# Moving a prefetch on the transfer queue, and the places of small matmuls between larger ones, in a perceiver kernel

## The chip, the cores and the metric

The kernel runs on one core of one Trainium2 chip. The metric is device time in microseconds (us) of one execution. Engines: TensorE (PE; PEld is its weight load), VectorE (DVE), ScalarE (ACT), GpSimd (POOL), SyncE (SP), which issues every DMA of this kernel from one queue (SPq in the profile).

## What is computed

128 tokens `x` of width 256 pass six residual blocks. The change touches the first, a cross attention to a context of 12,544 rows of width 192, with 16 heads of width 16:

```python
q = (x @ Wq + bq).reshape(B, N, NUM_HEADS, HEAD_DIM)
k = (y @ Wk + bk).reshape(B, M, NUM_HEADS, HEAD_DIM)
v = (y @ Wv + bv).reshape(B, M, NUM_HEADS, HEAD_DIM)
scores = jnp.einsum('bnhd,bmhd->bhnm', q, k) * scale
attn = jax.nn.softmax(scores, axis=-1)
out = jnp.einsum('bhnm,bmhd->bnhd', attn, v).reshape(B, N, IMAGE_DIM)
h = jax.nn.relu(out @ W1 + b1)
return h @ W2 + b2
...
x = x + _L0_xattn_ref(_layernorm(x, axis=-1), ctx_768, ...)
```

After it come self attention, an 8-expert block, a second cross attention to the same context (heads of width 64), a masked attention and a second 8-expert block.

## The kernel before, in words

**First pass (about 45 to 212 us).** The context is cut into 14 chunks (`NCH`) of 7 tiles of 128 rows. In each set c the engines take 16 "turns" in a fixed order: keys1, two maxima, ab, values, lo, two maxima, values, two maxima, values, keys0, two maxima, values (`ORDER0`, L266). PSUM is cut into four slots of two banks and turn i uses slot i % 4, so TensorE enters a turn only when the slot's earlier user has been read out (`turn_left`, L353). The `ab` turn transposes chunk c+1. On ScalarE that turn first casts chunk c+3 to half precision (`cast_chunk`, L1389, its copy is L1393), and only then copies the transposed part out of PSUM (L1439). The second pair of maxima uses the slot of `ab`: TensorE waits there for the copy of L1439.

A raw chunk (672 KB) lies in one of three buffers. `load_chunk(c)` (L540) waits until chunk c-3 has been cast and split, and then loads. The cast of chunk c waits for it. All transfers of the pass stand in one order on SP: the stores of the keys of each chunk (`store_keys`, L546; L551 and L553), the store of the values (`store_values`, L576, two DMAs at L579; the second waits for the fourth value copy of its chunk, which is the last turn of a set), from c = 4 three loads of values (`load_values0`, L587) and from c = 7 three loads of "late" keys (`load_late`, L574). An issue that waits holds all later ones.

**Group 0 (221 to 380 us).** Heads 0 to 7 are attended in 49 pairs of tiles. A tile is scored by four matmuls of 256 columns (`score0`), its exponential is taken by ScalarE (L1383), and a pair of tiles is weighed by 32 small matmuls one pair later (`weigh0`). Between them TensorE computes the scores of heads 8 to 15 in half precision, only to find their maxima: 154 "late" units (`score_late`, L1018), 11 for each chunk: whole, half, whole, half and so on five times, and a sixth half. A whole unit (W below) is two matmuls of 448 columns into banks 4 and 5 and is reduced by L1716 on VectorE; a half (H) is one matmul into bank 7, reduced by L1719. Each kind has one place in PSUM, so a W waits until the last W is reduced, and an H for the last H. `late_upto(p, place)` says how many units are done by a place of pair p: three places for each pair, ahead of the first score, ahead of the second, and ahead of the weighing. After the last unit VectorE makes the shift that group 1 needs.

**Group 1 (380 to 480 us)** is the same for heads 8 to 15, without late units.

Matmuls of all kinds are recorded at one line, L861, since they share the helper `mm`.

Of the kernel before, what the change touches and what calls it, by code (L numbers as in the profile page):

```python
# [13 lines left out]
P = 128  # L14
# [19 lines left out]
def bc(ap, axis, shape):  # L34
    return ap.unsqueeze(axis).to_broadcast(shape)
# [6 lines left out]
def perceiver_kernel(nc, d, out):  # L42
# [8 lines left out]
    NCH = NT // CH  # L51
# [9 lines left out]
    with ExitStack() as ctx:  # L61
        def sb(name, shape, dt):
            return ctx.enter_context(nc.sbuf_tensor(name, shape, dt))

        def sem(name):
            return ctx.enter_context(nc.semaphore(name))
# [27 lines left out]
        ident = sb("ident", [P, P], F32)  # L94
# [8 lines left out]
        ps = ctx.enter_context(nc.psum_tensor("ps", [P, 8, 512], F32))  # L103
# [6 lines left out]
        def dram(name, shape, dt=F16):  # L110
# [33 lines left out]
        max_scored, max_reduced, max_copied, max_merged, maxima_made, shift_made, shift_turned, rows_made = (  # L144
            sem(n) for n in ("max_scored", "max_reduced", "max_copied", "max_merged", "maxima_made", "shift_made",
                             "shift_turned", "rows_made"))
# [40 lines left out]
        L0, L1 = XA(), XA()  # L187
# [70 lines left out]
        shift_hi, shift_pair = small[:, 176:184].bitcast(F16), small[:, 144:176]  # L258
# [125 lines left out]
        O0_BANK, T0_BANK = 6, 7  # L384
        PAIRS0 = NT // 2
# [8 lines left out]
        def late_units():  # L394

            units = []
            for c in range(NCH):
                whole = [(c, G0 + h, None) for h in range(WHOLE)]
                halves = [(c, G0 + WHOLE + h, k) for h in range(HALVES) for k in range(2)]
                for a, b in zip(whole, halves):  # L400
                    units += [a, b]
                units += halves[WHOLE:]
            return units

        LATE = late_units()
# [9 lines left out]
            g, c = n // NCH, n % NCH  # L415
            return g * PAIRS0 + -(-(c + 1) * CH // 2)

        LATE_PLACES = 3

        def late_upto(p, place):  # L420

            return min(-(-len(LATE) * (LATE_PLACES * p + place + 1) // (LATE_PLACES * (PAIRS0 - 2))), len(LATE))

        def bank0(g, t):

# [102 lines left out]
        def sync(sp):  # L528
# [11 lines left out]
            def load_chunk(c):  # L540
                if c >= 3:
                    sp.wait_ge(ctx_hi_cast, c - 2)
                    sp.wait_ge(ctx_split, c - 2)
                sp.dma_start(ctx32[c % 3], ctx_dram[:, c * CW:(c + 1) * CW]).then_inc(ld_ctx[c % 3], 16)

            def store_keys(L, b):  # L546
                c, i = L.blocks[b]
                n = L.k0 + b
                rows, ks = slice(i * P, (i + 1) * P), slice(c * CLEN, (c + 1) * CLEN)
                sp.wait_ge(keys_hi, n + 1)  # L550
                sp.dma_start(L.dram[0][rows, ks], k_part(L, b, 0)).then_inc(st_hi[n % 3], 16)  # L551
                sp.wait_ge(keys_low, n + 1)
                sp.dma_start(L.dram[1][rows, ks], k_part(L, b, 1)).then_inc(st_low[n % 3], 16)  # L553
# [22 lines left out]
            def store_values(c):  # L576
                for u, own in enumerate((slice(0, 4 * VT0), slice(4 * VT0, VROW))):
                    sp.wait_ge(values0_out, 4 * c + 2 * u + 2)
                    sp.dma_start(values_dram[c, :, :, own], v_out[:, :, own]).then_inc(st_val[u], 16)  # L579
# [38 lines left out]
            load_chunk(1)  # L618
            load_split(ld_wv, L0.wv, d["L0_xattn_Wv"])
            load_chunk(2)  # L620
            load_chunk(3)
            for c in range(NCH):
                for i in range(L0.nI):
                    store_keys(L0, c * L0.nI + i)
                if c + 4 < NCH:
                    load_chunk(c + 4)
                if c:
                    store_values(c - 1)
                if c in (4, 5, 6):
                    load_values0(c - 4)  # L630
                if c in (7, 8, 9):
                    if c == 7:
                        sp.wait_ge(q_projected, 2)
                        sp.wait_ge(wv_made, 1)
                    load_late(c - 7)
# [223 lines left out]
        def tensor(pe):  # L859
            def mm(out_, lhsT, rhs, start, stop, **kw):  # L860
                return pe.matmul(out_, lhsT, rhs, start=start, stop=stop, **kw)  # L861

            def run_on(bank, n):

                for _ in range(n):
                    mm(ps[:, bank, :], ident16[:, :], bc(ident16[:, :], 1, [P, 4, P]), True, True)
# [120 lines left out]
            def score0(g, t):  # L987
                i, n = g * NT + t, g * NCH + t // CH
                bank = bank0(g, t)
                if g and t == 2:  # L990
                    pe.wait_ge(late_reduced, len(LATE))
                elif i >= 2:
                    pe.wait_ge(exped, i - 1 if g == 0 or t < 2 else i - 2)
                if t % CH == 0:
                    pe.wait_ge(ld_group[n % 4], 48 * (n // 4 + 1))
                own = slice(t % CH * P, (t % CH + 1) * P)
                for s in range(4):
                    ins = mm(ps[:, bank + s // 2, s % 2 * 256:(s % 2 + 1) * 256], KW0[n % 4][:, s, own],
                             q_one[:, (4 * g + s) * 256:(4 * g + s + 1) * 256], True, True)
                ins.then_inc(scored, 1)  # L1000

            def weigh0(g, t):
                i, n = g * NT + t, g * NCH + t // CH
                pe.wait_ge(exped, i + 1)
                if t % CH == 0:
                    pe.wait_ge(ld_val[n % 3], 16 * (n // 3 + 1))

                for k in range(2):
                    for r in range(4):
                        h = 4 * k + r  # L1010
                        v0 = t % CH * VT0 + h * VW0
                        ins = mm(ps[32 * r:32 * (r + 1), O0_BANK, (2 * g + k) * P:(2 * g + k + 1) * P],
                                 v_in[n % 3][:, v0:v0 + 32], p_whole[i % 4][:, h * P:(h + 1) * P],
                                 i == 0 and k == 0, t == NT - 1, skip_group_check=True)
                if t % 2:
                    ins.then_inc(weighed, 1)

            def score_late(j):  # L1018

                c, h, half = LATE[j]  # L1020
                if before := late_before(j):
                    pe.wait_ge(late_reduced, before)
                if j % LATE_PER_CHUNK == 0:
                    pe.wait_ge(ld_late[c % 3], 16 * (c // 3 + 1))
                for k in (0, 1) if half is None else (half,):
                    ins = mm(ps[:, 4 + k if half is None else T0_BANK, 0:MAXC], q_max[:, h * P:(h + 1) * P],
                             late_keys[c % 3][:, k * MAXC:(k + 1) * MAXC], True, True)
                ins.then_inc(late_scored, 1)

            def attend0():  # L1030
                first_pass(L0)
                pe.wait_ge(keys_const, 1)
                pe.wait_ge(q_placed, 1)
                done = 0
                for p in range(PAIRS0 + 1):
                    for place in range(LATE_PLACES):
                        while done < late_upto(p, place):
                            score_late(done)
                            done += 1
                        if place < 2 and p < PAIRS0:  # L1040
                            if p == place == 0:
                                run_on(0, 5)
                                pe.wait_ge(rows_made, 1)
                            score0(0, 2 * p + place)
                    if p:
                        weigh0(0, 2 * p - 2)
                        weigh0(0, 2 * p - 1)
                pe.wait_ge(shift_made, 2)
                mm(ps[L0.shift_rows, T0_BANK, 0:P], shift_pair, ident[:, :], True, True).then_inc(shift_turned, 1)
                pe.wait_ge(rows_made, 2)  # L1050
                for p in range(PAIRS0 + 1):
                    if p < PAIRS0:
                        score0(1, 2 * p)
                        score0(1, 2 * p + 1)
                    if p:
                        weigh0(1, 2 * p - 2)
                        weigh0(1, 2 * p - 1)
                pe.wait_ge(outT_made, 1)
                for k in range(4):
                    ins = pe.transpose(ps[:, T0_BANK, k * P:(k + 1) * P], att[:, 512 + k * P:512 + (k + 1) * P],  # L1060
                                       ident[:, :])
                ins.then_inc(outT_turned, 1)
# [1013 lines left out]
```

## Time and profile before

| | |
|---|---|
| median of three runs | 1465.37 us (1461.13 to 1466.96) |
| the profiled execution | 1466.96 us, span 1465.2 us, so 1.8 us outside the span |
| PE busy | 1365.2 us (93%) |
| DVE busy | 1110.8 us (76%) |
| ACT busy | 1071.5 us (73%) |
| granted TensorE clock | 0.994 of full speed on average |

The profile comes from one execution. A busy share is an average over very different stages, so the stages have to be looked at one by one. The end of a matmul in the records is modelled and overlaps the next one: the distance from start to start tells what TensorE spends. A bracket at the end of a row of the timeline is the idle time of that engine just before and what ended it.

### The profile page before, as it was taken

The numbers are of one execution on the slowest core, as the hardware profiler recorded it, in microseconds if no ns is written. First come the engines' busy times: TensorE is split into PE (matmuls) and PEld (weight loads), VectorE is DVE, ScalarE is ACT, GpSimd is POOL, SyncE is SP. The second block draws the span as 40 slices with busy tenths as digits, with TensorE's granted clock in tenths as the row PEclk, the third lists the DMA queues.
The fourth block names the chain that finished last, engine by engine and source line by source line (L and its number), as shares of the span: only waits on it lengthen the run. The fifth ranks groups of instructions, "written<-read, shape, count | busy, mean of one in ns | idle before, by whom it ended". The sixth has DMA issues, their size and how long they took to land.

```text
span 1465.2 us, 37841 instructions
## 1 busy us (share of the span) xinstructions
PE 1365.2 (93%) x15595; PEld 898.9 (61%) x15595; DVE 1110.8 (76%) x1609; ACT 1071.5 (73%) x1590; POOL 198.3 (14%) x196
## 2 busy tenths in 40 slices
PE   5888888999999899999999989999999999999989
PEld 2444455555677596333333347777777777777768
DVE  5767768887200576999999998888888888888864
ACT  4667655555899365888888878888888787888841
POOL 6423210000000004100000000000000004332640
PEclk9999999999999999999999999999999999999999
DMA  4556458455564664456655557777777689878920
GB/s 142 182 196 228 174 171 207 118 118 135 140 165 113 230 231 157 183 189 214 221 194 189 189 135 151 152 151 145 146 143 145 117 173 192 170 167 173 219 81 5
DMA packets 137138, 240.00 MB, mean 164 GB/s; under 512 B 10413, under 2 KB 120711, under 8 KB 136967
## 3 DMA queue, kind: packets, MB, share of 16 engines
q1 hardware_dynamic: 136966, 237.58, 61.5%
q8 instruction: 125, 2.05, 0.6%
q14 instruction: 47, 0.38, 0.1%
HBM read 159.30 MB, written 78.23 MB: 162 GB/s over the span
## 4 chain that ended last, share of the span: by engine, by line
PE 80%; DVE 11%; issue 3%; ACT 3%; POOL 1%; SPq 0%; DMA 0%; POOLq 0%; DVEq 0%; ACTq 0%
PE ps L861 79%; DVE W L1716 2%; DVE W L1633 2%; ACT W L1407 2%; DVE W L1603 1%; DVE p L1603 1%; DVE q_all L1603 1%; DVE W L1719 1%; DMA W<-in_ctx_dram 0%; ACT ps L1383 0%; PE ps L900 0%; DVE v L1603 0%; DVE v L1783 0%; DVE q_all L1936 0%; ACT W L1422 0%
## 5 line engine op out<-in xcount | busy, mean ns | idle before, releaser
L1383 ACT ACTIVATE p<-ps 128x512 f16<-128x512 f32 (+1 forms) x490 | 330.1, 683 | 107.2 <-PE ps L861 105.8
L1603 DVE TENSOR_TENSOR p<-ps,p 128x512 f16<-128x512 f32 (+1 forms) x467 | 350.8, 752 | 64.3 <-ACT ps L1383 61.4
L861 PEld LDWEIGHTS ps<-q_all,W 128*128 128x128 f16 (+1 forms) x3544 | 230.8, 99 | 73.8 <-DVE p L1603 8.6
L861 PE MATMUL ps<-q_all,W 128*128 128x128 f16 (+2 forms) x3544 | 266.0, 226 | 10.5 <-DVE p L1603 7.5
L1383 ACT ACTIVATE ps<-ps 128x512 f32<-128x512 f32 x392 | 235.8, 601 | 0.0
L861 PE MATMUL ps<-v,p 128*128 128x130 f16 x3136 | 169.8, 207 | 7.4 <-DVE p L1603 2.7
L861 PE MATMUL ps<-wv,ctxT_a_hi 128*128 128x512 f16 (+1 forms) x588 | 156.0, 347 | 12.8 <-DVE W L1633 10.0
L861 PEld LDWEIGHTS ps<-v,p 128*128 128x128 f16 x3136 | 147.6, 97 | 14.3 <-issue 4.8
L1603 DVE TENSOR_TENSOR v<-ps,v 128x512 f16<-128x512 f32 x196 | 135.5, 691 | 19.3 <-ACT v L1480 7.1
L861 PE MATMUL ps<-W,q_all 64*128 64x448 f16 (+2 forms) x620 | 126.1, 355 | 17.9 <-DVE W L1719 5.9
L861 PE MATMUL ps<-wv,ctxT_b 128*128 128x512 f16 (+1 forms) x504 | 136.9, 340 | 0.0
L861 PE MATMUL ps<-ctxT_a_hi,q_all 128*128 128x512 f16 x448 | 122.5, 355 | 3.1 <-DVE p L1603 2.5
L1383 ACT ACTIVATE W<-ps 128x1024 f32<-128x1024 f32 x98 | 95.3, 1023 | 32.0 <-PE ps L861 30.8
L861 PE MATMUL ps<-ctxT_b,q_all 128*128 128x512 f16 (+1 forms) x456 | 116.6, 357 | 0.0
L1422 ACT CAST W<-ps 128x1344 f16<-128x1344 f32 (+1 forms) x81 | 102.5, 1265 | 2.6 <-PE ps L861 2.5
L861 PE MATMUL ps<-wv,ctxT_a_lo 128*128 128x512 f16 (+1 forms) x294 | 101.8, 346 | 0.0
L1716 DVE TENSOR_REDUCE W<-ps 128x1 f32<-128x896 f32 x70 | 76.4, 1091 | 18.2 <-PE ps L861 15.5
L1409 ACT CAST p<-ps 128x896 f16<-128x896 f32 x75 | 68.0, 906 | 29.8 <-PE ps L861 29.8
L861 PE MATMUL ps<-ctxT_a_lo,q_all 128*128 128x512 f16 (+2 forms) x284 | 86.3, 336 | 0.8 <-DVE q_all L1603 0.8
L861 PEld LDWEIGHTS ps<-ctxT_a_hi,q_all 128*128 128x128 f16 x448 | 34.7, 97 | 71.1 <-issue 35.8
L1480 ACT CAST v<-ps 128x512 f16<-128x512 f32 x98 | 57.6, 588 | 27.9 <-PE ps L861 27.3
L1791 DVE COPY att<-ps 128x512 f32<-128x512 f32 x1 | 0.7, 692 | 97.8 <-PE ps L861 97.8
(281 smaller groups left out, 2088.6 us busy)
## 6 DMA issues: line engine op xcount, KB each, us to landing
W<-keys_hi SPq DMA_DIRECT2D x54, 896.0 KB, 8.1
W<-keys_low SPq DMA_DIRECT2D x27, 896.0 KB, 11.7
keys_hi<-p SPq DMA_DIRECT2D x75, 224.0 KB, 1.9
keys_low<-p SPq DMA_DIRECT2D x75, 224.0 KB, 1.9
keys_hi<-W SPq DMA_DIRECT2D x65, 224.0 KB, 2.1
keys_low<-W SPq DMA_DIRECT2D x65, 224.0 KB, 1.9
W<-values SPq DMA_DIRECT2D x28, 484.0 KB, 4.2
W<-in_L_ffn_W_dram SPq DMA_DIRECT2D x10, 1024.0 KB, 10.5
```

Of the source, the lines that this page charges most:

```text
L861: return pe.matmul(out_, lhsT, rhs, start=start, stop=stop, **kw)
L1383: return act.activation(out_, in_, ACT.Exp, scale=scale)
L1407: ins = act.activation(dst, src, ACT.Identity, bias=bk_scaled[:, i:i + 1])
L1409: ins = act.copy(dst, src)
L1422: act.copy(dst.rearrange("p (n k) -> p n k", n=banks), src).then_inc(max_copied, 1)
L1480: act.copy(v_tile(i)[:, :, 0:L1.dh], v_bank(i).rearrange("p (h c) -> p h c", h=8)).then_inc(values_hi_act, 1)
L1603: return dve.tensor_tensor(out_, a, b, op)
L1633: ins = dve.scalar_tensor_tensor(out=low, in0=src, scalar=bk_scaled[:, i:i + 1], in1=hi, op0=ALU.add, op1=ALU.subtract)
L1716: ins = dve.tensor_reduce(late_whole[:, h - G0, c:c + 1], ps[:, 4:6, 0:MAXC], AX.XY, ALU.max)
L1719: ins = dve.tensor_reduce(late_halves[:, h - G0 - WHOLE, k:k + 1], ps[:, T0_BANK, 0:MAXC], AX.X, ALU.max)
L1791: dve.tensor_copy(att[:, 512:1024], ps[:, O0_BANK, :]).then_inc(outT_made, 1)
```

## The change

In `sync`, `load_chunk(3)` is no longer issued ahead of the loop, and the load of chunk c+3 moves to the head of iteration c, ahead of the stores of that chunk's keys. It was behind them (as chunk c+4 of the iteration before). In `attend0`, the late units of group 0 have two places for each pair where they had three: behind both scores of the pair, and behind the weighing. `late_upto` becomes an expression in the loop, both groups share one loop, and in pair 0 the warming matmuls (`run_on(0, 5)`), the wait for `rows_made` and the scores come ahead of the first late units.

```diff
-        LATE_PLACES = 3
-
-        def late_upto(p, place):
-
-            return min(-(-len(LATE) * (LATE_PLACES * p + place + 1) // (LATE_PLACES * (PAIRS0 - 2))), len(LATE))
+        LATE_SPREAD = 2 * (PAIRS0 - 2)
...
             load_chunk(2)
-            load_chunk(3)
             for c in range(NCH):
+                if c + 3 < NCH:
+                    load_chunk(c + 3)
                 for i in range(L0.nI):
                     store_keys(L0, c * L0.nI + i)
-                if c + 4 < NCH:
-                    load_chunk(c + 4)
                 if c:
                     store_values(c - 1)
...
-                for p in range(PAIRS0 + 1):
-                    for place in range(LATE_PLACES):
-                        while done < late_upto(p, place):
-                            score_late(done)
-                            done += 1
-                        if place < 2 and p < PAIRS0:
-                            if p == place == 0:
-                                run_on(0, 5)
-                                pe.wait_ge(rows_made, 1)
-                            score0(0, 2 * p + place)
-                    if p:
-                        weigh0(0, 2 * p - 2)
-                        weigh0(0, 2 * p - 1)
-                pe.wait_ge(shift_made, 2)
-                mm(ps[L0.shift_rows, T0_BANK, 0:P], shift_pair, ident[:, :], True, True).then_inc(shift_turned, 1)
-                pe.wait_ge(rows_made, 2)
-                for p in range(PAIRS0 + 1):
-                    if p < PAIRS0:
-                        score0(1, 2 * p)
-                        score0(1, 2 * p + 1)
-                    if p:
-                        weigh0(1, 2 * p - 2)
-                        weigh0(1, 2 * p - 1)
+                for g in range(2):
+                    for p in range(PAIRS0 + 1):
+                        if p < PAIRS0:
+                            if p == 0:
+                                if g:
+
+                                    pe.wait_ge(shift_made, 2)
+                                    mm(ps[L0.shift_rows, T0_BANK, 0:P], shift_pair, ident[:, :], True,
+                                       True).then_inc(shift_turned, 1)
+                                else:
+                                    run_on(0, 5)
+                                pe.wait_ge(rows_made, g + 1)
+                            score0(g, 2 * p)
+                            score0(g, 2 * p + 1)
+                        for place in range(2):
+                            if g == 0:
+                                upto = min(-(-len(LATE) * (2 * p + place + 1) // LATE_SPREAD), len(LATE))
+                                while done < upto:
+                                    score_late(done)
+                                    done += 1
+                            if p and place == 0:
+                                weigh0(g, 2 * p - 2)
+                                weigh0(g, 2 * p - 1)
```

## Rows read from the trace of the kernel before

**Rows 1.** Busy time by stretch: first pass, group 0, group 1 (us, busy and instructions, clock, DMA)

```profile
51.00:187.00 136.00, 113.46 (x990) 66.41 (x990) 98.11 (x121) 91.77 (x120) 39.87 (x63) 1.00 0.57 198
221.50:372.00 150.50, 138.18 (x2028) 87.96 (x2029) 122.03 (x153) 90.20 (x92) 0.00 (x0) 1.00 0.56 140
384.00:474.00 90.00, 90.00 (x1824) 68.52 (x1820) 0.00 (x0) 87.87 (x93) 0.00 (x0) 1.00 0.58 144
```

**Rows 2.** Timeline of ScalarE: the casts of chunks 5 and 13 (start, us, what)

```profile
55.59 1.32 ACT L1393 CAST stage<-W 128x1344 f16<-128x1344 f32 x1
...
164.31 1.32 ACT L1393 CAST stage<-W 128x1344 f16<-128x1344 f32 x1
```

**Rows 3.** Chain that ended last, in order of time, inside one set

```profile
98.57 0.07 issue
98.65 5.29 PE ps L861 x38
```

**Rows 4.** Timeline of the same set, all engines

```profile
96.36 1.32 ACT L1393 CAST stage<-W 128x1344 f16<-128x1344 f32 x1
...
97.31 0.41 SPq L544 DMA_DIRECT2D W<-in_ctx_dram  x1
...
97.57 0.92 ACT L1439 COPY ctxT_a_hi<-ps 128x896 f16<-128x896 f16 x1
```

**Rows 5.** Timeline of SP's queue just ahead of it

```profile
92.47 0.52 SPq L579 DMA_DIRECT2D values<-q_all  x1
93.09 0.55 SPq L587 DMA_DIRECT2D W<-values  x1
```

**Rows 6.** Issue to landing, each queried by line: L544, L587, L574

```profile
DMA to landing us min/median/max: 4.2/4.6/6.1
...
DMA to landing us min/median/max: 4.5/4.6/4.6
...
DMA to landing us min/median/max: 3.2/3.3/4.5
```

**Rows 7.** DMA rate from 85 to 98.6 us, in 40 slices

```profile
GB/s 395 311 79 158 364 364 379 348 95 0 122 371 390 384 365 7 0 0 0 0 0 0 0 0 0 195 394 394 200 266 91 228 228 239 401 379 390 401 411 401
```

**Rows 8.** Timeline of TensorE in group 0: weigh, H, score, W

```profile
308.29 1.08 PE L861 MATMUL ps<-W 128*32 128x128 f32 x32
...
309.30 0.36 PE L861 MATMUL ps<-W,q_all 128*128 128x448 f16 x1
...
309.50 0.60 PE L861 MATMUL ps<-q_all,W 128*128 128x256 f16 x4
...
309.94 0.54 PE L861 MATMUL ps<-W,q_all 128*128 128x448 f16 x2
```

**Rows 9.** All reductions of whole late units (ns min/median/max, first to last start)

```profile
L1716 DVE TENSOR_REDUCE W<-ps x70: 1080/1091/1093, 221.7 to 371.7; 128x1 f32<-128x896 f32 x70
```

**Rows 10.** Timeline of VectorE: five whole reductions in a row

```profile
248.53 1.09 DVE L1716 TENSOR_REDUCE W<-ps 128x1 f32<-128x896 f32 x1 [0.19 <-PE ps L861]
...
250.65 1.09 DVE L1716 TENSOR_REDUCE W<-ps 128x1 f32<-128x896 f32 x1 [0.50 <-PE ps L861]
...
254.22 1.09 DVE L1716 TENSOR_REDUCE W<-ps 128x1 f32<-128x896 f32 x1 [0.87 <-PE ps L861]
...
255.96 1.09 DVE L1716 TENSOR_REDUCE W<-ps 128x1 f32<-128x896 f32 x1
...
257.80 1.09 DVE L1716 TENSOR_REDUCE W<-ps 128x1 f32<-128x896 f32 x1 [0.22 <-PE ps L861]
```

**Rows 11.** Timeline of TensorE, early: two of its longer pauses

```profile
22.50 0.61 PE L861 MATMUL ps<-ctxT_a_hi,wv 128*128 128x512 f16 x2 [1.80 <-DVE q_all L1603]
...
30.68 0.62 PE L861 MATMUL ps<-W,q_all 64*128 64x448 f16 x4 [2.28 <-DVE ctxT_b L1655]
```

**Rows 12.** Busy time by stretch around the later pause

```profile
25.00:30.00 5.00, 2.01 (x32) 1.16 (x29) 4.41 (x5) 4.28 (x5) 4.63 (x7) 1.00 0.60 177
30.00:35.00 5.00, 4.32 (x18) 1.47 (x18) 2.39 (x3) 1.10 (x2) 4.53 (x8) 0.66 0.14 56
```

## The prediction

> **What bounds the kernel now.** I read the busy time by stretch first. In the first pass TensorE is busy 113.5 of 136 us, in group 0 138.2 of 150.5 us and in group 1 all of the 90 us, at full clock [rows 1]. Group 1 keeps its order under the change, so only the first two stretches can move. Then I read the chain that ended last. In the first pass it comes, in each set, from the `lo` transposes to the second pair of maxima at 98.65 us and stays 5.29 us on TensorE without a pause [rows 3]. The sets follow each other at (164.31 - 55.59) / 8 = 13.59 us [rows 2], so whatever delays that pair delays the set and all behind it. Last I read the timeline around this point. ScalarE casts a chunk at 96.36 and then copies the transposed chunk from 97.57 to 98.49 [rows 4]. TensorE's earlier work ends at 98.57 [rows 3], so ScalarE has about 0.1 us to spare ahead of the pair. In group 0 the reader is to see that neither TensorE nor VectorE is full: the late units and their reductions wait for each other.
>
> **The moved load: where it goes.** Before, the load at 97.31 is for the cast one set later, at 96.36 + 13.59 = 109.95: it has 12.6 us to land, and needs 4.2 to 6.1 [rows 4, 6]. After the change it stands behind the second value store of the set before its cast. That store waits for the last turn of a set and is issued at 92.47; the next issue follows 0.62 us later, at 93.09, and one more 0.60 us later [rows 5]. The cast wants the data at 96.36, 3.89 us after the store's issue.
>
> Which loads: chunks 3 and 4 keep their place, since iteration 0 has no value store. Chunks 5 to 13, nine loads, move behind a value store; chunks 8 to 10 also behind a load of values (484 KB), chunks 11 to 13 behind a load of late keys (224 KB). The loads therefore go out 0.62 us after the store (chunks 5 to 7) or 1.22 us (8 to 13).
>
> How late: the trace has no such load directly behind a value store, so its landing is bounded by its own rows, 4.2 and 6.1 us [rows 6].
> - Chunks 5 to 7: I take the median 4.6, as only the value store stands ahead, issued 0.6 us earlier. 0.62 + 4.6 - 3.89 - 0.1 to spare = 1.2 us.
> - Chunks 8 to 10: a load of values issued at 93.09 lands 4.6 later [rows 6], at 97.7; 672 KB more at the 400 GB/s of the last slices [rows 7] take 1.7, so 99.4, which is 5.7 after its own issue. 1.22 + 5.7 - 3.99 = 2.9 us.
> - Chunks 11 to 13: a third of the size stands ahead (3.3 to land), so 3.3 + 1.7 - 0.6 = 4.4, near the median; I take 4.6. 1.22 + 4.6 - 3.99 = 1.8 us.
>
> Together 3 x (1.2 + 2.9 + 1.8) = 18 us. With every landing at 4.2 it is 3 x (0.8 + 1.4 + 1.4) = 11, with every one at 6.1 3 x (2.7 + 3.3 + 3.3) = 28. The delay is paid in full in each set: cast, copy, pair of maxima, 5.29 us of full TensorE, last value copy, value store and next load are one loop. What is queued behind the load on SP is the two key stores, 0.4 us later; they have two sets before their buffer is wanted, so nothing. What is queued behind the cast on ScalarE is the copy of the transposed chunk and a value copy; that is the price above. GpSimd splits the chunk after the cast, with more than a set to spare: nothing.
>
> The Trainium skill (DMA: Bandwidth & Descriptors, Anatomy of one DMA, SWDGE path) fits a transfer as 2.0 us and its bytes at 436 GB/s, which would be 3.6 us for this load and an estimate of some 6 us for the nine. The trace's shortest is 4.2 for the same load [rows 6], so the row decides.
>
> **The late units.** From start to start, TensorE spends 1.01 us on a weighing, 0.20 on an H and 0.44 on a score [rows 8], and so about 0.4 on a W, which is two of H's matmuls. I counted from the two formulas what lies between one W and the next; there are 69 such steps, 150.0 us in all [rows 9]. In the kernel before they are:
> - 23 with one H and at most two scores: 1.74 us each. This is the loop of one W place: matmuls, reduction, release (254.22 to 255.96) [rows 10].
> - 4 with an H and a weighing: 1.84 (255.96 to 257.80) [rows 10].
> - 29 with an H, a weighing and a score: 2.12 (248.53 to 250.65) [rows 10].
> - 13 with two H in a row: up to 3.57 (250.65 to 254.22) [rows 10], together the rest, 150.0 - 40.0 - 7.4 - 61.5 = 41.1.
>
> After the change: 23 with one H and at most two scores (1.74), 21 with an H and a weighing (1.84), 12 with an H, a weighing and two scores, 13 with two H. The twelve are not in the trace: 2.12 + 0.44 = 2.55, bounded by 2.12 (the second score hidden) and 2.12 + 0.60 (the whole record of a score). The thirteen: the second H waits for the first one's reduction, which stands behind the W's, until about 2.26 us after the W (3.57 less the H's 0.20, the weighing's 1.01 and 0.1 to switch), or later if the first H is later; then comes a weighing or two scores. That gives 3.6 for eight of them, 3.3 for one, and 2.6 to 2.9 for four, together 43; the bounds are 41 (as now) and 47 (all at 3.6). Sum 40.0 + 38.6 + 30.6 + 43.1 = 152.3, so +2.3.
>
> At the ends: the first W comes behind the two scores of pair 0 and not ahead of them, +0.3. Behind the last W now stand a score, H, score, H and the weighing, 3.57; after it H, weighing, H, 2.45: -1.1. The shift of group 1 has pairs 47 and 48 and the last weighing as its cover, about 5 us against the 1.1 us of small steps; uncovered it would cost those 1.1. Sum +1.5, between 2.3 - 5.2 - 2 - 0.8 = -6 and 2.3 + 1.9 + 4 - 0.8 = +7; fewer places with more units each save nothing, because each kind still has one place.
>
> Scores back to back need both score banks free. ScalarE takes 1.94 us for a pair's exponentials and is busy 90.2 of 150.5 us [rows 1], so they are: nothing.
>
> **Sum.** 1467.0 (the profiled execution, 1465.2 and 1.8 around it) + 18 + 1.5 = 1486.5. That execution is 1.6 us over the median of 1465.4, by which it is 1484.9. I say 1487, since the value load ahead of chunks 8 to 10 could also slow the pass a little more.
>
> **Rivals.**
> 1. The clock falls in the new pauses. After a pause of 2.28 us TensorE's clock was 0.66 on average over five us [rows 11, 12]: of its two levels, 2.4 GHz for 1.6 us and 1.2 GHz for 3.4. After one of 1.80 us it was 1.00 from 25 to 30 us [rows 11, 12]. The new pauses are 1.2 us in three sets, 1.8 in three and 2.9 in three. Each fall costs at most half of 3.4, 1.7 us, in a stretch that TensorE fills. Three falls: +5, 1492; six: +10, 1497. Against it: TensorE is busier ahead of the new pauses than it was ahead of 30.68. The Trainium skill (TensorE: Matmul & The Clock Gate, HAM oscillation) tells of a kernel whose clock falls at each wait for a DMA; by it this rival's time would be the forecast.
> 2. The queue is fuller than I take it and all nine loads land like the slowest, 6.1: 1467 + 28 + 1.5 = 1496.5.
> 3. Not slower: ScalarE does not wait, because with the queue otherwise empty the load lands in time. It must land within 3.3 us for chunks 5 to 7 and 2.7 for 8 to 13. Then only the late units remain: 1468.5. For it speaks that nothing moved for 3 us ahead of the value store [rows 7]; against it the 4.2 of the fastest of fourteen [rows 6].
> 4. The late units cost or gain at their bounds, -6 or +7, with the loads as forecast: 1479 or 1492.
>
> **Chances.** Forecast 0.50, clock 0.20, fuller queue 0.12, late units at a bound 0.12, not slower 0.06. 0.5% is 7.3 us, which is about what a measurement of this kernel can tell from no change. Slower by more holds all but the third rival: 0.93; within 0.5% 0.05; faster 0.02, for which the third rival and a gain of the late units would have to meet. The range takes the low bounds without the third rival, 1467 + 11 - 2 = 1476, and reaches to the clock and the fuller queue, 1500.
>
> **What would show it.** In the profile after, the first pass should show ScalarE's L1393 waiting for the DMA of the context nine times, 1.2 to 2.9 us each, and the casts 14.8 to 16.5 us apart in place of 13.59, most from chunk 8 to 10. L544 should be issued 0.6 or 1.2 us behind the second L579. L1716 should run from first to last in 152, not 150 us, with steps of 2.55 where there are two scores and a weighing. Group 1 should take its 90 us. I am wrong if the casts stay at 13.59, if the clock falls between 55 and 180 us, or if exponentials begin to hold up the scores.

## The result, and the profile after

The changed kernel takes 1510.84 us (median of four runs, 1508.62 to 1515.91) against 1463.36 us for the kernel before (four runs, 1461.13 to 1466.96). The ratio is 1.033, with a 95% interval of 1.029 to 1.037: 47 us slower. I forecast 1487 us, 22 slower, in a range of 1476 to 1500. The direction was right; the size was less than half of it, and the time lies outside the range.

The busy time by stretch, with the same columns as in [rows 1]: the first pass with its nine late sets, group 0 from the first to the last reduction of a whole unit, and group 1.

```profile
52.00:230.00 178.00, 126.68 (x964) 70.06 (x962) 94.87 (x118) 90.15 (x115) 35.68 (x63) 0.88 0.46 152
269.00:419.90 150.90, 140.28 (x2029) 87.94 (x2028) 121.27 (x151) 89.04 (x93) 0.00 (x0) 1.00 0.55 139
431.50:521.50 90.00, 90.00 (x1825) 68.46 (x1816) 0.00 (x0) 87.87 (x92) 0.00 (x0) 1.00 0.58 145
```

Group 1 fills TensorE as before, and group 0 takes 151.0 us from its first to its last whole reduction where it took 150.0. In the first pass TensorE's granted clock is 0.88, where it was 1.00, and TensorE is busy 71% of the time where it was 83%. Nearly all of the loss is there: the first whole late unit is reduced at 269.1 us where it was at 221.7 [rows 9], 47.4 us later. The two spans differ by 44.4 us only, since the stages behind group 1 are some 3 us longer in the profile before, which is the slowest of its four executions.

ScalarE's casts of chunks 5 to 13 in the timeline after (the line is L1388 now); the bracket is ScalarE's idle time before the cast. These answer to [rows 2]:

```profile
56.86 1.31 ACT L1388 CAST stage<-W 128x1344 f16<-128x1344 f32 x1 [1.82 <-DMA W<-in_ctx_dram]
74.59 1.31 ACT L1388 CAST stage<-W 128x1344 f16<-128x1344 f32 x1 [4.10 <-DMA W<-in_ctx_dram]
93.07 1.31 ACT L1388 CAST stage<-W 128x1344 f16<-128x1344 f32 x1 [2.28 <-DMA W<-in_ctx_dram]
112.06 1.31 ACT L1388 CAST stage<-W 128x1344 f16<-128x1344 f32 x1 [3.78 <-DMA W<-in_ctx_dram]
132.38 1.31 ACT L1388 CAST stage<-W 128x1344 f16<-128x1344 f32 x1 [4.09 <-DMA W<-in_ctx_dram]
152.82 1.31 ACT L1388 CAST stage<-W 128x1344 f16<-128x1344 f32 x1 [4.13 <-DMA W<-in_ctx_dram]
172.17 1.31 ACT L1388 CAST stage<-W 128x1344 f16<-128x1344 f32 x1 [3.02 <-DMA W<-in_ctx_dram]
190.88 1.31 ACT L1388 CAST stage<-W 128x1344 f16<-128x1344 f32 x1 [3.50 <-DMA W<-in_ctx_dram]
210.00 1.31 ACT L1388 CAST stage<-W 128x1344 f16<-128x1344 f32 x1 [3.04 <-DMA W<-in_ctx_dram]
```

All nine wait for their chunk, 29.8 us together. Here and below, such a row gives start, duration and what ran. The distances between them are 17.7 to 20.4 us where they were 13.59. A wait alone does not explain a distance: from 112.06 to 132.38 it is 20.32, of which 13.59 is the old set and 4.09 the wait; 2.64 are left. The chain that ended last, around the cast of chunk 8, in order of time (start, us, what), with [rows 3] as its counterpart:

```profile
103.86 0.40 ACT q_all L1426
...
104.27 0.52 SPq L575
...
104.89 0.55 SPq L583
...
105.54 6.49 DMA W<-in_ctx_dram
...
113.27 0.91 ACT ctxT_a_hi L1434
114.18 0.09 issue
114.27 7.87 PE ps L856 x36
```

This is the loop that the prediction drew: last value copy, value store, load of values, load of the chunk, cast and copy, TensorE. But the load took 6.49 us and not 5.7, and the stretch of TensorE behind it takes 7.87 us and not 5.29. The busy time of that stretch shows why:

```profile
114.27:122.20 7.93, 7.93 (x42) 3.96 (x42) 3.43 (x4) 3.39 (x6) 3.19 (x6) 0.64 0.19 72
```

The clock there is 0.64 on average: of its two levels, the 1.2 GHz one held for some 70% of it. By set, from cast to cast:

```profile
56.86:74.59 17.73, 11.63 (x105) 6.75 (x101) 10.89 (x15) 9.38 (x12) 3.97 (x7) 1.00 0.55 184
74.59:93.07 18.48, 13.91 (x99) 7.53 (x99) 9.16 (x11) 9.47 (x13) 3.97 (x7) 0.82 0.36 118
93.07:112.06 18.99, 12.92 (x99) 7.14 (x99) 10.42 (x14) 9.48 (x13) 3.96 (x7) 0.91 0.49 156
112.06:132.38 20.32, 13.95 (x99) 7.53 (x99) 9.86 (x12) 9.47 (x13) 3.96 (x7) 0.83 0.49 159
```

Each is to be read with the wait of the cast at its start, and "left over" is the distance less 13.59 us and less the wait of the cast at its end. Behind 1.82 us the clock is 1.00 and nothing is left over (17.73 - 13.59 - 4.10 = 0.04). Behind 2.28 it is 0.91 and 1.6 us are left over. Behind 4.10 and 3.78 it is 0.82 and 0.83, and 2.6 are left over. The other sets agree: 0.83 and 2.7 left behind 4.09, 0.82 and 2.7 behind 4.13, 0.91 and 1.6 behind 3.02, 0.82 and 2.5 behind 3.50. With 1.4 for the last, the time from its cast to its last value store against that of the kernel before, it is 17.9 us. 29.8 + 17.9 = 47.7, close to the 47.4 us by which group 0 begins later.

### The profile page after: what moved, and what is told of

Read it like the earlier page. It is cut to its first block, busy times and chain, and to the rows that moved or that the text cites. A ratio compares the mean times of both kernels' runs of the same rounds, so it can differ in the third digit from the quotient of the medians.

```text
span 1509.6 us, 37841 instructions
## 1 busy us (share of the span) xinstructions
PE 1383.9 (92%) x15595; PEld 904.0 (60%) x15595; DVE 1109.6 (74%) x1609; ACT 1071.6 (71%) x1590; POOL 195.2 (13%) x196
## 4 chain that ended last, share of the span: by engine, by line
PE 78%; DVE 9%; issue 5%; DMA 4%; ACT 3%; SPq 1%; POOL 0%; POOLq 0%; ACTq 0%; DVEq 0%
PE ps L856 78%; DMA W<-in_ctx_dram 4%; DVE W L1711 2%; DVE W L1598 1%; DVE p L1598 1%; DVE q_all L1598 1%; DVE W L1714 1%; ACT W L1402 1%; ACT ctxT_a_hi L1434 1%; DVE W L1628 1%; ACT ps L1378 0%; SPq L575 0%; DVE q_all L1931 0%; ACT p L1378 0%; DVE v L1598 0%
## 5 line engine op out<-in xcount | busy, mean ns | idle before, releaser
L856 PE MATMUL ps<-q_all,W 128*128 128x128 f16 (+2 forms) x3544 | 262.4, 226 | 10.3 <-DVE p L1598 5.2
L856 PE MATMUL ps<-wv,ctxT_a_hi 128*128 128x512 f16 (+1 forms) x588 | 160.7, 357 | 11.8 <-DVE W L1628 10.9
L856 PE MATMUL ps<-wv,ctxT_b 128*128 128x512 f16 (+1 forms) x504 | 141.9, 351 | 0.0
L856 PE MATMUL ps<-wv,ctxT_a_lo 128*128 128x512 f16 (+1 forms) x294 | 104.9, 357 | 0.0
L856 PEld LDWEIGHTS ps<-W,q_all 64*128 64x128 f16 (+2 forms) x620 | 37.9, 100 | 91.5 <-issue 45.9
L1664 DVE TENSOR_REDUCE small<-ps 128x1 f32<-128x896 f32 x56 | 60.8, 1085 | 40.9 <-PE ps L856 40.9
```

Source lines behind the costliest of these rows:

```text
L1664: ins = dve.tensor_reduce(mpart[:, among(L, h), n:n + 1], ps[:, 2 * pair:2 * pair + 2, 0:MAXC], AX.XY, ALU.max)
```

## The experiments

**1. Each half of the change alone.** First the transfer queue alone, in the kernel before:

```diff
-            load_chunk(3)
             for c in range(NCH):
+                if c + 3 < NCH:
+                    load_chunk(c + 3)
                 for i in range(L0.nI):
                     store_keys(L0, c * L0.nI + i)
-                if c + 4 < NCH:
-                    load_chunk(c + 4)
```

> The kernel before with only the order of the transfer queue changed (the load of a context chunk behind the value store); the late units keep three places. Theory A, by the trace after: the loads hold nearly all of the +47 us, 30 us as the wait of ScalarE for the chunk and 15 us as work of TensorE at half clock behind each wait: 1463 + 44 = 1507 us, casts 17.7 to 20.4 us apart. Rival B: the two halves of the change work on each other (the late units suffer from what the first pass leaves), and the loads alone cost the 20 us of the prediction: 1483.

Measured: 1507.72 us, ratio 1.030 (1.028 to 1.032), +44 us. Nine casts wait 29.1 us together and lie 17.8 to 20.7 us apart.

Then the late units alone: the changed kernel with the old order of the queue, which is the diff above turned round.

> The changed kernel with the transfer queue of the kernel before; only the places of the late units differ. Theory A: 69 steps between whole reductions sum to about 151 instead of 150 us, ends -1: 1463 + 0 to 2 us. Rival B: fewer places cost 5 us or more: 1468 or more.

Measured: 1464.33 us, ratio 1.0005 (0.9996 to 1.0013). The two halves add up: 44 + 1 against 47, within the spread of the runs. Theory A holds in both; the loads are nearly the whole of the loss.

**2. Keep TensorE busy while it waits.** Loads only, and in the nine late sets 14 multiplications of the identity, where TensorE waits for the copy of the transposed chunk:

```diff
                 slot = PAIR[L.n][i]
+                if L is L0 and kind == "max" and i and BEFORE[0][i] is not None and TURNS[0][BEFORE[0][i]][0] == "ab":
+                    if 5 <= TURNS[0][BEFORE[0][i]][1] + 2 < NCH:
+                        run_on(2 * PAIR[0][i - 1], 14)
                 for left in turn_left(L, BEFORE[L.n][i]):
                     pe.wait_ge(*left)
```

> As the loads-only kernel, but in the nine sets with a late load TensorE multiplies 14 times 512 columns of the identity (3 us at 2.4 GHz) into a bank that is free, just where it would stand still waiting for the copy of the transposed chunk. Theory A (the clock falls because TensorE stands still): granted clock 1.00 from 55 to 230 us, the 37 or 38 matmuls behind the wait take 5.3 us again and not 8, the total falls by 10 to 15 us against loads only, to about 1493 to 1497. Rival B (the longer stretch behind the wait is due to something else, such as the busy transfer engines or other engines that are late): no gain or a loss, 1507 or more.

Measured: 1496.65 us, ratio 1.023 (1.021 to 1.025). That is 11 us faster than loads only, with more work in it, and inside Theory A's range. (The two profiled executions lie 16 us apart: that of loads only is its slowest, this one its fastest.) The busy time of the same stretch, and the chain of this kernel around chunk 8:

```profile
52.00:230.00 178.00, 150.59 (x1211) 83.75 (x1208) 105.36 (x132) 100.59 (x130) 41.40 (x66) 1.00 0.50 166
```

```profile
101.33 6.84 DMA W<-in_ctx_dram
...
109.42 0.91 ACT ctxT_a_hi L1441
110.33 0.05 issue
110.37 5.29 PE ps L860 x38
```

This load is no faster (6.84 us), but the clock stays at 1.00 and the stretch behind the wait is back at 5.29 us. So TensorE's pause is what halves the clock, and not the fuller queue or another engine. The nine waits sum to 27.3 us in place of 29.1, because chunk 6 lands in 5.1 us here and in 7.5 in loads only; nearly all the rest of the gain is clock. From cast to cast, less 13.59 us and the wait, nothing is left over in five of eight sets and 0.3 us in one; in two the 3 us of filling outlast a short wait by 1.1 us, which is one reason why it does not give back all of the 18.

**3. Where on the queue the load becomes late.** The load of chunk c+5 between the two halves of the value store of chunk c:

```diff
             load_chunk(2)
             load_chunk(3)
+            load_chunk(4)
             for c in range(NCH):
                 for i in range(L0.nI):
                     store_keys(L0, c * L0.nI + i)
-                if c + 4 < NCH:
-                    load_chunk(c + 4)
...
                 for u, own in enumerate((slice(0, 4 * VT0), slice(4 * VT0, VROW))):
+                    if u == 1 and c + 5 < NCH:
+                        load_chunk(c + 5)
                     sp.wait_ge(values0_out, 4 * c + 2 * u + 2)
```

> The kernel before, with the load of chunk c+5 issued between the two halves of the value store of chunk c: behind the first half (early in the set), ahead of the second half, which waits for the last turn of the set. Theory A (what makes the load late is the wait of the second value store, for the last turn of the set): the load goes out about 5 us earlier than in the changed kernel, has some 9 us to land, and the time is that of the kernel before, 1463 +- 3. Rival B (any place behind a value store puts the load too deep into the queue of transfers): casts still wait, 1475 or more.

Measured: 1464.83 us, ratio 1.0007 (0.9995 to 1.0019). The timeline of its SP queue:

```profile
86.24 0.52 SPq L581 DMA_DIRECT2D values<-q_all  x1
86.86 0.55 SPq L544 DMA_DIRECT2D W<-in_ctx_dram  x1
91.25 0.52 SPq L581 DMA_DIRECT2D values<-q_all  x1
```

The load stands behind one value store here too, and costs nothing: it goes out 4.4 us ahead of the second one. So it is not enough to stand behind a value store; the load has to stand behind the wait of the second half, for the last turn of the set, to become late. How much of the 44 us that wait alone costs, and how much what is issued behind it, is the next experiment.

**4. What makes the landing long.** Three kernels around the same place. In the first, the two lines of the last diff stand behind the `wait_ge` instead of ahead of it, so the load goes out at the moment when the second store would.

> As the kernel with the load between the halves of the value store, but the load goes out behind the wait for the last turn of the set and ahead of the second half itself. Against loads only it leaves 0.6 us later-issued transfers out of its way in sets 5 to 7, 1.2 us in the others, and nothing stands ahead of it among the transfers. Theory A (the landing is long because of what stands ahead on the transfer engines): landing 4.2 to 4.6 us, so ScalarE waits 0.3 to 0.8 us in each of nine sets and the clock stays up: 1463 + 3 to 8 = 1466 to 1471. Rival B (the landing is long because of the transfers issued behind the load): landing stays at 5.5 to 7, waits of 1.5 to 3 us, clock falls in some: 1480 or more.

Measured: 1470.58 us, ratio 1.0048 (1.0033 to 1.0063). Two of its nine casts:

```profile
98.09 1.31 ACT L1394 CAST stage<-W 128x1344 f16<-128x1344 f32 x1 [0.47 <-DMA W<-in_ctx_dram]
112.34 1.31 ACT L1394 CAST stage<-W 128x1344 f16<-128x1344 f32 x1 [0.62 <-DMA W<-in_ctx_dram]
```

Its nine loads land in 4.5 to 5.2 us, though the second value store (424 KB) goes out 0.4 us behind each and the key stores from 1 us behind. The nine waits are 6.4 us together, the clock stays up, and the whole costs 7 us, in Theory A's range. So the wait of the second half by itself costs 7 of the 44 us; the other 37 come with what stands between that wait and the load.

In the second, the load goes out directly behind the value store, ahead of the load of values or of late keys (the edit against the kernel before):

```diff
             for c in range(NCH):
+                if c == 1:
+                    load_chunk(4)
                 for i in range(L0.nI):
                     store_keys(L0, c * L0.nI + i)
-                if c + 4 < NCH:
-                    load_chunk(c + 4)
                 if c:
                     store_values(c - 1)
+                    if c + 4 < NCH:
+                        load_chunk(c + 4)
                 if c in (4, 5, 6):
                     load_values0(c - 4)
```

> Loads only, but the load of the chunk goes out directly behind the value store, ahead of the load of values (chunks 8 to 10) and of late keys (chunks 11 to 13). Theory A: 0.6 us earlier in six sets and less ahead of it, so waits of about 2 to 2.5 us there in place of 3.0 to 4.3; the clock still falls behind most of them: 1508 - 5 to 10 = 1498 to 1503. Rival B (the transfer behind the load slows it as much as the one ahead did): gain of only 6 x 0.6 = 4 us or less, 1504.

Measured: 1495.90 us, ratio 1.022 (1.021 to 1.024), 12 us less than loads only, more than the 5 to 10 that I expected. The waits sum to 22.3 in place of 29.1 us.

In the third, loads only, the key stores that follow are held until the load has landed:

```diff
                 if c + 3 < NCH:
                     load_chunk(c + 3)
+                    if c >= 2:
+                        sp.wait_ge(ld_ctx[c % 3], 16 * ((c + 3) // 3 + 1))
```

> Loads only, but the key stores that follow the load on the queue are issued once it has landed (nine sets). Theory A (what is ahead and how fast a load moves sets the landing): landing within 0.3 us of loads only (5.2, 7.5, 5.6, then 6.5 to 6.8 and about 5.8), time 1508 +- 3. Rival B (the load shares the transfer engines with the key stores issued behind it): landing falls by 1 us or more to 4.3 to 5.5, the time by 10 to 15, to 1493 to 1498.

Measured: 1493.47 us, ratio 1.020 (1.015 to 1.024), 14 us less than loads only, in Rival B's range. Its four executions lie unusually far apart, from 1486.6 to 1500.3, but all below the fastest of loads only, 1503.9. The waits sum to 20.8 us in the profiled one, of 1496.4 us. From the load's issue to the cast, as a mean over the nine sets, it takes:

| kernel | issue to cast | sum of the waits | clock, 52 to 230 us |
|---|---|---|---|
| changed kernel | 6.3 us | 29.8 us | 0.88 |
| loads only | 6.2 | 29.1 | 0.88 |
| ahead of the other loads | 5.9 | 22.3 | 0.93 |
| key stores held back | 5.3 | 20.8 | 0.92 |
| load ahead of the second value store | 4.7 | 6.4 | 1.00 |

So what is ahead of the load and what is behind it both go with a longer landing. Holding back the four key stores of a set, issued 0.5 to 3.8 us behind the load in loads only, takes 0.9 us off it, a little less than Rival B said; Theory A of the third kernel, that only what stands ahead counts, has fallen. But in the last row of the table stores are issued behind the load as well, and with nothing new ahead the load takes 4.7 us. So the 0.9 us is shown for loads with a value store ahead of them, in six sets also another load, and not for loads without. That transfers share engines would explain both; no run here shows how.

**5. The cast behind the copy.** Loads only, and on ScalarE:

```diff
-                        if n + 2 < NCH:
-                            cast_chunk(n + 2)
                         act.wait_ge(ab_turned, n + 1)
                         act.copy(ctxT_a_hi[:, n * CLEN:(n + 1) * CLEN],
                                  ps[:, i % 4 * 2, :].bitcast(F16)[:, 0:CLEN]).then_inc(hi_out, 1)
+                        if n + 2 < NCH:
+                            cast_chunk(n + 2)
```

> Loads only, with the cast of the chunk placed behind the copy of the transposed chunk on ScalarE, so that the copy which TensorE awaits is no longer behind the wait for the load. Theory A (ScalarE runs in order, so the wait only moves on by one turn: TensorE gets its pair of maxima and is then held by the next copies of ScalarE, the value copy and the copied maxima): gain 0.4 to 1 us in each of nine sets, 1508 - 4 to 9 = 1499 to 1504. Rival B (only the copy of the transposed chunk is what holds TensorE): the waits vanish, 1470 or less.

Measured: 1497.47 us, ratio 1.023 (1.020 to 1.025), 10 us less than loads only, slightly past Theory A's range of 4 to 9. The list of waits of the first pass has a new line:

```profile
PEld ps L860 <- ACT q_all L1430: 24.7, 11, 3.7
```

TensorE gets its pair of maxima and then stands for ScalarE's value copy, the next one behind the wait (us in total, times, longest). The clock is 0.94 from 52 to 230 us. The wait has moved on to the copies behind the cast, and Rival B falls.

The same edit in the kernel before:

> The kernel before, with the cast of the next chunk placed behind the copy of the transposed chunk on ScalarE. Theory A (in the steady sets TensorE comes to that copy at the same moment as the copy ends, 98.57 against 98.49 us, so nothing is to be gained; the later copies of ScalarE come 0 to 1.3 us later): within 3 us of the kernel before, either way. Rival B (the copy is what holds the second pair of maxima also in the kernel before): gain of 5 us or more over fourteen sets.

Measured: 1465.10 us, ratio 1.0002 (0.9991 to 1.0014). Nothing is held there without a late load.

**6. The early falls of the clock.** The kernel before has falls of its own ahead of the steady sets. A kernel with fillings in two of its pauses, from which I expected up to 2 x 1.7 us, gave no result: the one ahead of 30.68 us [rows 11, 12] would write a bank that VectorE still reads there. The next pause, ahead of the first value products, was filled alone:

```diff
             def values0(c, u, slot):
+                if c == u == 0:
+                    run_on(2 * slot, 8)
                 pe.wait_ge(wv_made, 1)
```

> The kernel before, with 8 filling matmuls of 512 columns ahead of the first value products, where TensorE pauses from 39.1 to 41.1 us and then runs 3.4 us at half clock. Theory A (the pause halves the clock): clock 1.00 from 40 to 45 us and up to 1.7 us gained, 1462 to 1463.5 against 1464. Rival B (something else sets the pace there, or the clock falls all the same): no difference.

Measured: 1465.09 us, ratio 1.0002 (0.9991 to 1.0013), so no gain. In its profile the clock from 40 to 45 us is 1.00, where it was 0.66 in that of before. But it is also 1.00 in the profiles of nine of the ten other kernels, which do not fill this pause. The three rows are the kernel before, this one, and the one with the load between the halves:

```profile
40.00:45.00 5.00, 3.90 (x24) 2.47 (x25) 2.09 (x5) 1.66 (x4) 4.68 (x10) 0.66 0.59 185
...
40.00:45.00 5.00, 4.76 (x50) 2.96 (x48) 3.60 (x6) 3.26 (x5) 4.29 (x9) 1.00 0.70 236
...
40.00:45.00 5.00, 4.67 (x56) 3.34 (x56) 4.88 (x7) 4.45 (x7) 3.67 (x8) 1.00 0.34 126
```

So this run does not show that the filling kept the clock up; in this early stage the falls lie elsewhere from one profile to the next (here the clock is 0.86 from 25 to 40 us, and 0.89 in the profile before). Why nothing is gained stays open too. The cast of chunk 5 starts at 55.62 us in this profile and at 55.59 in that of before [rows 2], although TensorE came to this stretch 1.6 us later (its matmuls of 30.68 stand at 32.27). In the profile before it is GpSimd that releases TensorE at 41.09, which may be what sets the pace there. No kernel of this study beats the kernel before.

## Why the prediction was wrong, step by step

- **What bounds the stages, and the loop of a set: right.** All nine moved loads and no other are waited for, by the cast of L1388, and the chain passes through the points that were named. That nothing in the set hides the delay was right too: what is left over in a set is 0.04 us where the clock stays up.
- **The issue times: right.** 0.62 and 1.22 us behind the second value store in [rows 5], and 0.62 (104.27 to 104.89) and 1.27 us (to 105.54) after.
- **The landing: the term that was mis-sized.** I took 4.6, 5.7 and 4.6 us for the three groups of chunks. In the profile after, it was 5.2, 7.5 and 5.6; 6.5, 6.8 and 6.8; 5.7, 6.2 and 5.8. The sum is 29.8 us of waits for 18 forecast. Three things failed in the step. I let a load move at the 400 GB/s of the last slices of [rows 7], in which by the order of the queue key stores move; in the slices where the value load should move the same row has 91 to 266 GB/s. I counted only what stands ahead of the load: experiment 4 puts 0.9 us of it on the key stores behind it. And I took the landings of [rows 6] as one spread, though what stands ahead of them differs. These are the landings of the loads issued at 97.31, 110.90 and 124.48, the three that have a load of values 4.2 us ahead of them on the queue:

```profile
DMA to landing us min/median/max: 6.0/6.0/6.0
...
DMA to landing us min/median/max: 6.1/6.1/6.1
...
DMA to landing us min/median/max: 5.8/5.8/5.8
```

  Of the other five issued from 56 to 152 us, four land in 4.2 to 4.6 us and one in 5.4. So chunks 8 to 10, with a load of values only 0.65 us ahead, should not have been put at 5.7, below rows with more room, and 6.1 us was no upper bound: the nine landed in up to 7.5. Why chunk 6 takes 7.5 us in three kernels (changed, loads only, ahead of the other loads) and 5.1 to 6.3 in the other four kernels with a late load stays open.
- **The clock: the rival that I should have put into the sum.** I gave it 0.20 and at most 1.7 us for each of up to six sets. It came in eight of nine sets, at 1.4 to 2.7 us each, 17.9 us in all. By the clocks of these sets, five of the falls last about twice the 3.4 us that [rows 12] show (0.82 over 18.48 us is 6.7 us at half clock). The rival was priced with pauses of 1.2 to 2.9 us; they were 1.8 to 4.1, so the error of the landing was paid twice. The Trainium skill (TensorE: Matmul & The Clock Gate, HAM oscillation) tells of a kernel whose clock falls at each wait for a DMA, which was nearer than my weight for it; the trace agrees in eight of nine sets and not behind the 1.82 us.
- **The late units: right, closely.** By the trace after, the steps between whole reductions are 23 with one H at 1.72 to 1.74 us, the 21 with an H and a weighing at 1.73 to 1.85, the twelve with two scores at 2.40 to 2.56 (2.55 forecast), those with two H up to 3.65. Here are one of the twelve and one of the largest, each from its whole reduction to the next:

```profile
280.79 1.09 DVE L1711 TENSOR_REDUCE W<-ps 128x1 f32<-128x896 f32 x1
283.35 1.09 DVE L1711 TENSOR_REDUCE W<-ps 128x1 f32<-128x896 f32 x1 [0.87 <-PE ps L856]
...
286.92 1.09 DVE L1711 TENSOR_REDUCE W<-ps 128x1 f32<-128x896 f32 x1 [0.21 <-PE ps L856]
290.56 1.09 DVE L1711 TENSOR_REDUCE W<-ps 128x1 f32<-128x896 f32 x1 [0.87 <-PE ps L856]
```

  The sum is 151.0 us for 152.3 forecast and 150.0 before, and the edit alone measures +0.7 us for +1.5.
- **The combination.** Landings at their bound (+10) and the clock in six sets (+10) were rivals 2 and 1, each alone within the range. They have one cause in common, the pause, and should have been added: 1467 + 28 + 1.5 + 10 = 1506.5 was the high end that my own numbers gave. The measured 1510.8 lies above even that, as both terms came out larger than their highest values: 29.8 us for 28, and 17.9 for 10. The base hides some of it: 1467 was the slowest execution of the kernel before, 3.6 us above its median of four.

## What to carry to other kernels

Moving an issue on an in-order queue is to be priced by the instruction that it now stands behind: here a prefetch cost nothing ahead of the second half of a store, 7 us behind the wait of that half for the end of the stage, 32 us behind the half itself as well, and 44 us with one load more ahead in six of the nine sets. A transfer on the critical loop is to be sized by a row in which the same kind of transfers stands ahead of it and behind it; a median over rows with different neighbours hides what the neighbours cost. Where a change makes TensorE stand still in every round, the pause and the slow clock behind it belong into one sum: here 30 us of waiting brought 18 us more, and filling matmuls gave 11 us back.

## What the runs showed of the hardware

In the profile after, TensorE's clock stayed at 1.00 over the set behind a wait of ScalarE of 1.8 us; behind 2.3 and 3.0 us it was 0.91 over some 19 us, behind 3.5 to 4.1 us 0.82 to 0.83. This is not a rule of the length alone. With the load ahead of the other loads (experiment 4), a pause of TensorE of 1.94 us was followed by a fall, 0.90 over the set and 1.6 us left over, and one of 3.49 us by none:

```profile
147.93 0.74 PE L863 MATMUL ps<-W,q_all 64*128 64x448 f16 x4 [1.94 <-ACT ctxT_a_hi L1441]
184.01 0.56 PE L863 MATMUL ps<-W,q_all 64*128 64x448 f16 x4 [3.49 <-ACT ctxT_a_hi L1441]
...
145.71:163.36 17.65, 13.20 (x104) 7.21 (x101) 10.67 (x15) 9.47 (x13) 3.96 (x7) 0.90 0.58 193
181.79:197.66 15.87, 11.34 (x99) 6.64 (x99) 8.97 (x11) 9.37 (x13) 3.97 (x7) 1.00 0.46 148
```

With the key stores held back, waits of 2.59 and 2.78 us were followed by 0.04 and 2.9 us. Over the late sets of the five kernels in the table, pauses of TensorE of 1.9 to 3.5 us went either way, and of two pauses of 1.93 us only one was followed by a fall. Three microseconds of multiplying the identity into an unused bank kept the clock at 1.00 in all nine sets (experiment 2).

A 672 KB load that lands in 4.6 us in the median of the kernel before took 5.3 us on average with transfers ahead of it alone, 6.2 us with 224 KB stores issued behind it as well, and 4.7 us with stores issued behind it and nothing new ahead.
